# Two more masks copied into the bank by VectorE; second norm's transposes and the router one transposed score later

## The diff under test

Steps 20 and 26 join those whose mask is copied by VectorE. The copy for step 20 stands ahead of `normalise(1)` in VectorE's order, that for step 26 between the two parts of the second norm. The transposes of the second norm (`transpose_xn2`, and on ScalarE the copy of their result) follow step 28 in place of 27, and the router's matmuls (`route`) step 30 in place of 29.

```diff
-        SEEDED = (22, 23, 24)
+        SEEDED = (20, 22, 23, 24, 26)
...
-                if n == 27:
+                if n == 28:
                     transpose_xn2(0)
-                if n == 29:
+                if n == 30:
                     route(0)
...
                 if n == 21:
                     from_misc(onatT_done, o_natT[:, 0, :], onatT_ready, 0)
-                if n == 27:
+                if n == 28:
                     from_misc(xn2T_done, xn2T[:, 0, :], xn2T_ready, 0)
...
             seed_bias(1)
+            seed_masks(20)
             normalise(1)
             seed_masks(22)
             seed_masks(23)
             seed_masks(24)
             second_norms(0)
+            seed_masks(26)
             second_norms_b(0)
```

## The computation

```python
scores = einsum('bhd,bnhd->bhn', q, k) / sqrt(16)       # 512 x 512, 8 heads
scores = where(adjacency == 0, -1e9, scores)
attn = softmax(scores); attn = where(adjacency == 0, 0, attn)
x = x + einsum('bhn,bnhd->bhd', attn, v).reshape(512, 128) @ Wo.T + bo
xt = layernorm(x)
probs = softmax(xt @ Wr + br); top_p, top_idx = top_k(probs, 2)
weights = top_p / top_p.sum()
h = gelu((layernorm(xt) * ln_g[e] + ln_b[e]) @ W1[e] + b1[e])    # 128 -> 512
y[e] = h @ W2[e] + b2[e]
x = x + sum over the two chosen experts of weights * y[e]
```

## The kernel as it stood

| | |
|---|---|
| time, median of 3 runs | 112.85 us (112.57 to 113.63) |
| the profiled execution | 112.3 us, its span 110.5 us |
| granted TensorE clock | 1.0 |
| TensorE matmuls busy | 103.4 us (94%) |
| VectorE busy | 79.7 us (72%) |
| ScalarE busy | 72.3 us (65%) |
| GpSimd busy | 31.3 us (28%) |
| the chain that ended last | TensorE 77%, DMA 8%, ScalarE 6%, VectorE 2% |
| mask matmuls of the transposed scores (line 494) | 29, of 32 steps |
| copies of masks by VectorE (line 918) | 3, for steps 22, 23 and 24 |

### One profiled run, no edit

The page is one execution under the profiler, slowest core; times in us unless marked ns, Lnnn a source line. Parts: engine busy times, 40 slices in busy tenths (PEclk is TensorE's granted clock), DMA queues, the critical chain, the costliest instruction groups (busy, mean ns, idle before and its releaser), DMA issues.

```text
span 110.5 us, 2391 instructions
## 1 busy us (share of the span) xinstructions
PE 103.4 (94%) x821; PEld 85.2 (77%) x821; DVE 79.7 (72%) x279; ACT 72.3 (65%) x153; POOL 31.3 (28%) x43
## 2 busy tenths in 40 slices
PE   5867999979999999999999999999999999999991
PEld 2424756647666667657689999999999999999990
DVE  5888699789377795766996738979998566673331
ACT  1346999739899497687887665655656565656530
POOL 5346890097849440050203233202000000000000
DMA  1887897230660150320000000000000100000001
GB/s 38 238 278 168 190 312 287 79 113 6 193 190 3 42 156 1 118 75 0 6 0 0 3 6 0 0 0 0 6 0 8 42 0 6 0 0 0 0 6 47
DMA packets 9065, 7.23 MB, mean 65 GB/s; under 512 B 1038, under 2 KB 7358, under 8 KB 9054
## 3 DMA queue, kind: packets, MB, share of 16 engines
q1 hardware_dynamic: 7982, 6.48, 18.6%
q0 software_dynamic: 128, 0.14, 2.1%
q10 hardware_dynamic: 944, 0.46, 1.4%
HBM read 6.72 MB, written 0.26 MB: 63 GB/s over the span
## 4 chain that ended last, share of the span: by engine, by line
PE 77%; DMA 8%; ACT 6%; SPq 4%; DVE 2%; issue 1%
PE bank L585 24%; PE bank L497 7%; PE bank L570 7%; PE bank L494 7%; PE bank L571 7%; PE bank L572 7%; PE bank L513 6%; DMA KA<-minus_ones 5%; PE bank L454 5%; DMA QA<-nmaxT 2%; PE bank L704 2%; ACT KA L733 2%; PE bank L433 1%; ACT QA L733 1%; DVE junk L900 1%; ACT L812 1%
## 5 line engine op out<-in xcount | busy, mean ns | idle before, releaser
L812 ACT ACTIVATE PT<-bank,cols 128x256 f32<-128x256 f32 x64 | 30.1, 475 | 18.9 <-PE bank L572 18.9
L585 PE MATMUL bank<-w_sb,PT 128*128 128x128 f32 x240 | 36.4, 274 | 0.0
L585 PEld LDWEIGHTS bank<-w_sb,PT 128*128 128x128 f32 x240 | 31.8, 190 | 0.0
L900 DVE CUSTOM_DVE_ANT_0 junk<-bank,maskb 128x512 bf16<-128x512 f32 x32 | 21.7, 690 | 6.0 <-PE bank L454 5.8
L570 PE MATMUL bank<-xe_part,w_part 128*128 128x256 f32 x64 | 23.2, 363 | 0.1
L763 ACT ACTIVATE PT<-bank 128x512 f32<-128x512 f32 x32 | 18.0, 596 | 4.3 <-PE bank L497 3.7
L571 PE MATMUL bank<-xe_part,w_part 128*128 128x256 f32 x64 | 18.1, 282 | 0.0
L572 PE MATMUL bank<-xe_part,w_part 128*128 128x256 f32 x64 | 18.0, 281 | 0.0
L497 PE MATMUL bank<-QA,KA 66*128 66x256 f32 x64 | 17.7, 371 | 0.0
L1043 DVE SCALAR_TENSOR_TENSOR acc<-bank,wexp,acc 128x128 f32<-128x128 f32 x30 | 9.2, 346 | 10.4 <-PE bank L585 9.5
L454 PE MATMUL bank<-KA,QA 66*128 66x512 f32 x32 | 13.5, 432 | 1.7 <-DVE mx L900 0.9
(11 more groups left out here) (138 smaller groups left out, 136.4 us busy)
## 6 DMA issues: line engine op xcount, KB each, us to landing
w_sb<-in_L_ffn_W_dram SPq DMA_DIRECT2D x16, 256.0 KB, 5.4
adj_sb<-in_adj_dram SPq DMA_DIRECT2D x2, 512.0 KB, 5.7
adj_sb<-in_L_ffn_b_dram SPq DMA_DIRECT2D x1, 512.0 KB, 4.6
hn_sb<-in_L_gnn_h_neigh_dram ACTq DMA_DIRECT2D x1, 256.0 KB, 3.9
x_sb<-in_x_dram SPq DMA_DIRECT2D x1, 128.0 KB, 3.1
x_sb<-in_x_dram ACTq DMA_DIRECT2D x1, 128.0 KB, 3.8
out_dram<-acc SPq DMA_DIRECT2D x1, 128.0 KB, 2.3
out_dram<-acc SPq DMA_DIRECT2D x2, 64.0 KB, 1.5
```

Of the source, the lines that this page charges most:

```text
L585: last = pe.matmul(bank[S_BANK[m % 2]][:, t * P:(t + 1) * P], hid[:, n % NH_RING, t * P:(t + 1) * P], w2_sb[:, e, c, :], start=(m == 0 and ...
L812: act.activation(hid[:, n % NH_RING, :], bank[X_BANK[(NU * NX_U + n) % len(X_BANK)]][:, 0:TOK], ACT.Gelu, bias=cols[:, C_B1 + n % HALF_E:C ...
L900: dve.tensor_tensor_reduce(out=junk[:, n % 2, :], in0=bank[S_BANK[n % 2]][:], in1=maskb[:, unit[u][0] * HT + t, :], scale=1.0, scalar=-3e3 ...
```

## Expected

TensorE was taken to set the time, with 77% of the chain that ended last. Terms 0 (score 20), + 0.1 (score 26) and - 0.18 (transposes) summed to -0.1 us: 112.75 us, range 112.3 to 113.3.

## On the chip

The edit cost 0.99% of the run time.

The changed kernel took 113.70 us (median of 4, 113.32 to 114.20), the kernel before 112.71 us beside it: ratio 1.0099, 95% interval 1.0056 to 1.0142. Its profiled execution took 113.32 us with a span of 110.8 us; that of before took 112.3 us with 110.5 us. The time counts something that the span doesn't: 1.8 us before, and 2.5 us now. Call it the time beyond the span, an execution's time less its span (spans are known to 0.1 us). It may lie ahead of the first instruction or behind the last: the difference alone doesn't say which.

A forecast was written before the change was run, and what follows sets the result against it.

The forecast's parts named there:

- Step 20's saving of 0.2 us becomes a wait, gain 0: TensorE, score 20: copy seeds the bank in time, but transposes two scores later wait for their product until 44.29; gain 0.
- Step 26 waits about 0.3 us for its copy and loses about 0.1: TensorE, score 26: bank wanted at 48.59, copy ends near 48.85; waits about 0.3, saves about 0.2, so 0.1 us lost.
- The copy doesn't delay the norm: VectorE, second norm: free from 48.21, the copy for score 26 ends near 48.85, before 49.04, so no delay.
- The later transposes lose a wait of 0.18 us: TensorE, second norm's transposes: a wait of about 0.18 us goes when they come one score later.
- The experts' input comes some 0.4 us later, with time to spare: VectorE, input of the experts: arrives some 0.4 us later, and VectorE has the time.
- Sum: -0.1 us, and so 112.75 us: Whole kernel: 0 for score 20, + 0.1 for score 26, - 0.18 for the transposes; -0.1 us, time 112.75 us.
- The rival named for the slower side: Copy for 26 slows GpSimd's root or ends late; first expert 0.5 us or more later, 113.4 us; no chance of its own.

## Looking back

### Why the prediction was wrong

The main cause of the measured outcome: the change altered the length of two engines' compiled programs, and that cost 0.6 to 1 us outside the span (the profile's stretch from the first to the last instruction). The time beyond the span, an execution's time less its span, was 1.74 to 1.84 us in 56 executions of the kernel before, and 2.14 to 3.12 us in 13 of the changed one. With all of the change kept but TensorE's program padded back to 1744 instructions (it had 1742) and VectorE's cut back to 316 (it had 320), the kernel took 112.42 us where the kernel before took 112.57 (ratio 0.9991, 0.9961 to 1.0021), and the time beyond the span went from 2.45 us back to 1.80. With two instructions of waiting taken out of TensorE's program in the kernel before, and nothing else, that time rose from 1.78 to 2.46 us and the kernel took 113.36 us where it had 112.74.

Point by point, what was forecast against what was measured. The steps are those of the transposed scores, and the stage is the stretch from step 18 to the first expert:

- *Step 20's saving of 0.2 us becomes a wait, gain 0.* Right. TensorE waits 0.18 us for the product that the transposes read.
- *Step 26 waits about 0.3 us for its copy and loses about 0.1.* Right: the wait was 0.29 us, and with the two copies alone the stage was 0.13 us longer (11.49 for 11.36).
- *The copy doesn't delay the norm.* Right: VectorE was idle 0.24 us more after it, until GpSimd's root came.
- *The later transposes lose a wait of 0.18 us.* Right: with the later places alone the stage was 0.21 us shorter (11.15), and that kernel took 112.21 us for 112.50.
- *The experts' input comes some 0.4 us later, with time to spare.* The size was off: ScalarE takes one exponential more ahead of the copy that VectorE waits for, and the input begins 9.52 us after step 18 in place of 8.83, so 0.69 us later. The first expert didn't wait.
- *Sum: -0.1 us, and so 112.75 us.* In the stage the sign held and the size was smaller: 11.33 us in each of three traces with all of the change, 11.34 to 11.36 in four with neither the copies nor the places, so -0.03 us. The two parts measured alone add up to -0.08 (0.13 less 0.21); where the other 0.05 went is open. As a forecast of the time the sum failed, and this is the step that failed: the sum went straight from the stage to the time, as if the 1.8 us between the profiled execution's time (112.3) and its span (110.5) were a constant. It went to 2.5 to 3.0 us in the four executions compared. The rival named for the slower side, a first expert 0.5 us later through a copy that slows GpSimd's root or ends late itself, had nothing to do with it: the root began 6.36 us after step 18 and took 1.40 us in both kernels, the norm's wait still ended on it, and the first expert came no later after step 18.

How TensorE's length does it is seen in part. Its instructions come in packets of 16 KB, 256 instructions each. In the kernel before the seventh starts in the half microsecond from 106.5, under the last matmuls, and the time beyond the span is the same to 0.1 us in 56 executions. In the kernel before shortened by two instructions the seventh starts after the end (in the half microsecond from 111.5, the span being 111.0), and in a second trace of the changed kernel 1.4 us or more after it; in both kernels the time beyond the span scatters by about 1 us. In the changed kernel's first trace and in that of the two copies alone no seventh packet is recorded at all. The Trainium skill, "Runtime: NRT & Kernel Launch", section "Instruction fetch mechanics", says that a sequencer fetches the next page of 16 KiB while it executes the current one, and calls the cost of crossing such a boundary mostly hidden. The traces agree in the size (33 GB/s over half a microsecond is 16 KB) and in that a packet comes every 11.5 to 14.5 us while TensorE works. That the seventh isn't hidden once no matmul is left, and that the end of the program waits for exactly this fetch, is argued from these places, not shown; nor is it shown why two instructions put it off by about 4 us or more, where the last 16 matmuls with their loads start within 1.7 us. Only one pair of lengths was run for each engine.

Of VectorE's part only the length is shown: four instructions more in the kernel before, holding nothing but met waits, brought the time beyond the span from 1.8 to 2.16 us, and the change with TensorE's length alone put back kept 2.17. No fetch inside the span was gained or lost by it (four packets of the smaller kind in each page), and why it costs 0.38 us is open. The two parts don't add up simply: TensorE's alone gave 2.46 us, both together 2.45 in nine executions and 2.77 in the first four.

The first comparison (ratio 1.0099, 0.99 us between the medians) was larger than what repeated (1.0031, 0.57 us), for the most part because the time beyond the span scatters: its median was 2.77 us in those four executions and 2.45 in the next nine. By the time alone the repeat doesn't separate the kernels (0.9990 to 1.0073); by the time beyond the span every execution does. In the first profile 0.33 us were lost ahead of step 18, where the programs do the same. In the nine executions the spans' median was 110.6 us, and 110.7 in the kernel before beside them, so this isn't taken for the change's.

### What to carry to other kernels

Where the expected difference is a few tenths of a microsecond, take the time less the span for each execution before any stage is looked at: here it separated the kernel before from the changed one without overlap (1.74 to 1.84 against 2.14 to 3.12 us) while the times overlapped. If it moves with an edit, count the instructions of each engine's compiled program, waits included, and pad or trim them to the old lengths with waits that are already met; what is left is the change's own worth. A work item moved from one engine to another also changes the lengths of their programs, and with them the place of each fetch of instructions; by what is seen here the one to look at first is the one nearest the end.

### What the runs showed of the hardware

- Fewer instructions can take longer: two instructions of waiting less in TensorE's program cost 0.62 us by the medians (113.36 for 112.74). The time beyond the span grew by 0.68 us (1.78 to 2.46), and the stage stayed at 11.36 us, with all engines doing the same work.
- Four instructions more on VectorE, early and without work, cost 0.36 to 0.38 us beyond the span by the medians, and 14 executions with VectorE at that length and TensorE at its old one all lay within 2.12 to 2.21 us beyond the span.
- The time beyond the span didn't follow the granted clock: the kernel before had 1.77 us of it at 0.985 (span 112.2 us) and 1.75 us at 0.928 (span 118.9 us), and 1.74 to 1.84 us in 47 executions at full clock.
